# Attention with query chunks outside and head quads inside, and each chunk's later stages placed beside the next chunk's key tiles

## What was changed

The chunk of queries becomes the outer loop of attention and the quad of heads the inner one. While one chunk's key tiles run, TensorE, at fixed key tiles, also works on the chunk before: output projection, transposes, gates, products, routing logits and counts, all in one PSUM bank (SIDE). VectorE does that chunk's normalisation, FFN, routing and slots between its evictions, and GpSimd scatters a chunk's rows in 16 indirect DMAs once its slots are there. The last chunk's side work follows the last key tile. The accumulator is one bank in place of two, with a semaphore (acc_free) from the eviction to the next iteration's first values matmul. The values of all heads lie in one buffer (VQ); the weights' ring, the shared expert's weights and some scratch have buffers of their own. The inverse square root of these chunks is made on VectorE by Newton steps in place of ScalarE's Sqrt.

```diff
-ACC = 6
+ACC, SIDE = 6, 7
+PERIOD = QUADS * NT
...
-        VQ = XNT[:, 0:2 * NT * 4 * VW].rearrange("p (b t h w) -> p b t h w", b=2, t=NT, h=4)
+        VQ = sb("VQ", [P, NT, NH, VW])
+        WRING = sb("WRING", [P, RING, HID * 3])
+        ws = sb("ws", [P, 2, HID])
+        wsd = sb("wsd", [P, 2, P])
+        ROOT = sb("ROOT", [P, 3, TPC])
+        FF = sb("FF", [P, 3, TPC * E0])
...
                     load_weights(r, r)
                 turns = 1 if i == 3 else 2
+                sp.wait_ge(AS[i - 2 if i == 3 else i - 1].out_ready, ITERS)
                 sp.wait_ge(s.scattered, 16 * NT * TOPK)
                 for r in range(RING):
...
                 s = MS[i]
-                pool.wait_ge(s.slots, 1)
                 if i == 3:
                     pool.wait_ge(SET.fill, 32)
                 for j in range(NT * TOPK):
-                    if j == NT * TOPK // 2:
-                        pool.wait_ge(s.slots, 2)
+                    if j % (TPC * TOPK) == 0:
+                        pool.wait_ge(DS.slots, j // (TPC * TOPK) + (1 if i == 3 else NCH + 1))
                     nc.gpsimd.indirect_dma_start(XD, bass.IndirectOffsetOnAxis(srow[:, j:j + 1], 0), XNW[:, j // TOPK, :],
                                                  None, bounds_check=ROWS - 1, oob_is_err=False).then_inc(s.scattered, 16)
...
+            def inverse_root(y, v):
+                h, w = ROOT[:, 0, :].bitcast(I32), ROOT[:, 1, :]
+                link(nc.vector.tensor_scalar(h, v.bitcast(I32), 1, None, ALU.logical_shift_right))
+                link(nc.vector.tensor_scalar(y.bitcast(I32), h, -1.0, 1597463007.0, ALU.mult, ALU.add))
+                for _ in range(3):
+                    link(nc.vector.tensor_tensor(w, y, y, ALU.mult))
+                    link(nc.vector.scalar_tensor_tensor(out=w, in0=w, scalar=-0.5, in1=v, op0=ALU.mult, op1=ALU.mult))
+                    link(nc.vector.scalar_tensor_tensor(out=y, in0=w, scalar=1.5, in1=y, op0=ALU.add, op1=ALU.mult))
+            def chunk_norm(c, dst, done):
+                ts_ = slice(TPC * c, TPC * c + TPC)
+                for t in range(TPC * c, TPC * c + TPC):
+                    last = nc.vector.bn_stats(st[:, t, :], X[:, t, :])
+                link(last)
+                for t in range(TPC * c, TPC * c + TPC):
+                    last = nc.vector.bn_aggr(mv[:, t, :], st[:, t, :])
+                link(last)
+                link(nc.vector.tensor_scalar(sm[:, 0, ts_], mv[:, ts_, 1], LN_EPS, None, ALU.add))
+                inverse_root(sm[:, 2, ts_], sm[:, 0, ts_])
+                for t in range(TPC):
+                    tt = TPC * c + t
+                    last = nc.vector.tensor_scalar(dst[:, t, :], X[:, tt, :], mv[:, tt, 0:1], sm[:, 2, tt:tt + 1],
+                                                   ALU.subtract, ALU.mult)
+                last.then_inc(done, 1)
...
-                def step(it):
-
-                    b = it % 2
+                def evict(it):
+                    at = AT[:, it % QUADS, :]
                     dve.wait_ge(s.out_ready, it + 1)
-                    at = AT[:, it, :]
-                    got = PS[:, ACC + b, :]
-                    nc.vector.tensor_copy(at, got).then_inc(oc, 1)
-                    nc.vector.stream_shuffle(RS, got, [HD] * 32).then_inc(oc, 1)
-                    if it < ITERS - 2:
-                        q = (it + 2) // NCH
-                        nc.vector.tensor_copy(VQ[:, b, :, :, 0:HD], V4[:, :, q, :, :]).then_inc(s.v_ready, 1)
-                    dve.wait_ge(oc, it * 4 + 2)
-                    nc.vector.reciprocal(RS, RS).then_inc(oc, 1)
-                    dve.wait_ge(oc, it * 4 + 3)
-                    nc.vector.tensor_tensor(at, at, RS, ALU.mult).then_inc(oc, 1)
-                    dve.wait_ge(oc, it * 4 + 4)
+                    nc.vector.tensor_copy(at, PS[:, ACC, :]).then_inc(s.acc_free, 1)
+                    dve.wait_ge(s.acc_free, it + 2)
+                    nc.vector.stream_shuffle(RS[:, :], at, [HD] * 32).then_inc(oc, 1)
+                    dve.wait_ge(oc, it * 3 + 1)
+                    nc.vector.reciprocal(RS[:, :], RS[:, :]).then_inc(oc, 1)
+                    dve.wait_ge(oc, it * 3 + 2)
+                    nc.vector.tensor_tensor(at, at, RS[:, :], ALU.mult).then_inc(oc, 1)
 
                 for it in range(ITERS):
-                    step(it)
-                nc.vector.tensor_copy(km[:, 7:8], AT[:, ITERS - 1, 0:1]).then_inc(s.heads_done, 1)
-                for c in range(NCH):
-                    dve.wait_ge(s.values, NCH + c + 1)
-                    last = nc.vector.tensor_tensor(X[:, TPC * c:TPC * c + TPC, :], X[:, TPC * c:TPC * c + TPC, :],
-                                                   PS[:, c, :].rearrange("p (t d) -> p t d", t=TPC), ALU.add)
-                link(last)
-                nc.vector.tensor_copy(km[:, 6:7], X[:, 0, 0:1]).then_inc(s_x_ready, 1)
+                    evict(it)
+                    c, q = it // QUADS - 1, it % QUADS
+                    if it == QUADS - 1:
+                        route_setup()
+                    if it % QUADS == QUADS - 1:
+                        after_attention(i, it // QUADS)
+                        if rope:
+                            before_routing(i, it // QUADS)
+                    elif c >= 0 and q == 0:
+                        if rope:
+                            turn_and_route(i, c)
+                        else:
+                            second_ffn(i, c)
+                            before_routing(i, c)
+                    elif c >= 0 and q == 1:
+                        if rope:
+                            place(i, c)
+                        else:
+                            turn_and_route(i, c)
+                    elif c >= 0 and q == 2 and not rope:
+                        place(i, c)
+                if not rope:
+                    second_ffn(i, NCH - 1)
+                    before_routing(i, NCH - 1)
+                turn_and_route(i, NCH - 1)
+                place(i, NCH - 1)
+            def route_setup():
+                nc.vector.tensor_copy(XNW[:, :, P + TOPK:PW], CST[:, C_DEST:C_DEST + NT * TOPK].rearrange("p (t k) -> p t k", t=NT))
+            def after_attention(i, c):
+                done = NCH if i == 4 else 0
+                xc = X[:, TPC * c:TPC * c + TPC, :]
+                dve.wait_ge(DS.out_projected, done + c + 1)
+                link(nc.vector.tensor_tensor(xc, xc, PS[:, SIDE, :].rearrange("p (t d) -> p t d", t=TPC), ALU.add))
+                if i == 1:
+                    chunk_norm(c, XNC, SF.normed)
+            def second_ffn(i, c):
+                ts_ = slice(TPC * c, TPC * c + TPC)
+                dve.wait_ge(SF.in_psum, c + 1)
+                nc.vector.tensor_copy(XNT[:, c * CH:c * CH + CH], PS[:, SIDE, :]).then_inc(SF.turned, 1)
+                lg = PS[:, SIDE, 0:TPC * E0].rearrange("p (t e) -> p t e", e=E0)
+                ge, pp, ov = (FF[:, k, :].rearrange("p (t e) -> p t e", e=E0) for k in range(3))
+                shape = [P, TPC, E0]
+                dve.wait_ge(FS.gates, c + 2)
+                link(nc.vector.tensor_reduce(sm[:, 3, ts_], lg, AX.X, ALU.max))
+                nc.vector.tensor_tensor(ge, lg, sm[:, 3, ts_].unsqueeze(2).to_broadcast(shape), ALU.subtract).then_inc(FS.shifted, 1)
+                dve.wait_ge(FS.exps, c + 2)
+                link(nc.vector.tensor_reduce(sm[:, 4, ts_], pp, AX.X, ALU.add))
+                link(nc.vector.reciprocal(sm[:, 5, ts_], sm[:, 4, ts_]))
+                link(nc.vector.tensor_tensor(ge, pp, sm[:, 5, ts_].unsqueeze(2).to_broadcast(shape), ALU.mult))
+                link(nc.vector.tensor_scalar(ov, ge, TOP_P, None, ALU.is_gt))
+                link(nc.vector.tensor_reduce(sm[:, 6, ts_], ov, AX.X, ALU.add))
+                nc.vector.tensor_scalar(sm[:, 7, ts_], sm[:, 6, ts_], -0.5, 0.5 * E0, ALU.mult, ALU.add)
+                link(nc.vector.scalar_tensor_tensor(out=sm[:, 4, ts_], in0=sm[:, 6, ts_], scalar=0.5,
+                                                    in1=ge[:, :, 1], op0=ALU.mult, op1=ALU.mult))
+                link(nc.vector.tensor_tensor(sm[:, 3, ts_], sm[:, 7, ts_], ge[:, :, 0], ALU.mult))
+                for r in range(2):
+                    dve.wait_ge(FS.products, NT // 2 + 2 * c + r + 1)
+                    for e in range(2):
+                        for k in range(2):
+                            t = TPC * c + 2 * r + k
+                            last = nc.vector.scalar_tensor_tensor(
+                                out=X[:, t, :], in0=PS[:, SIDE, 2 * P * k + P * e:2 * P * k + P * e + P],
+                                scalar=sm[:, 3 + e, t:t + 1], in1=X[:, t, :], op0=ALU.mult, op1=ALU.add)
+                        if e == 0:
+                            link(last)
+                    last.then_inc(FS.banks_free, 1)
+                dve.wait_ge(FS.banks_free, NT // 2 + 2 * c + 2)
+            def before_routing(i, c):
+                ts_ = slice(TPC * c, TPC * c + TPC)
```

(213 more changed lines are left out.)

240 lines of the change are left out of this document (101 added, 139 removed).

## The program it belongs to

```python
def reference(...):
    x = x + 0.5 * _L0_ffn_ref(_layernorm(x), gate_W, expert_W, out_W)      # stage 0
    x = x + _L0_attn_ref(_layernorm(x), Wq, bq, Wk, bk, Wv, bv, Wo, bo)    # stage 1
    x = x + 0.5 * _L0_ffn_ref(_layernorm(x), gate_W, expert_W, out_W)      # stage 2
    x = x + 0.5 * _L1_ffn_ref(_layernorm(x), centroids, wg, wu, wd, ...)   # stage 3
    x = x + _L1_attn_ref(_layernorm(x), Wqkv, bqkv, Wout, bout)            # stage 4
    x = x + 0.5 * _L1_ffn_ref(_layernorm(x), centroids, wg, wu, wd, ...)   # stage 5

def _L0_ffn_ref(x, gate_W, expert_W, out_W):
    p = softmax(x @ gate_W.T)                      # 8 gates
    scale = (how many gates are over 0.3, by slot) * p
    return (sum over e of scale[:, e] * (x @ expert_W[e].T)) @ out_W.T

def _L1_ffn_ref(xf, ...):
    shared = silu(xf @ sg) * (xf @ su) @ sd
    xn = xf / norm(xf)
    the 4 best of 8 groups by xn, then the 4 best experts within them; gates = softmax(top_scores)
    pos = cumsum(onehot(expert), over all tokens) - 1     # place of the row in its expert's buffer
    keep = pos < capacity
    rows are scattered to [expert, pos]; h = silu(buf @ wg) * (buf @ wu); out = h @ wd
    each token adds up its four rows, weighted by its gates
```

## The kernel as it stood

| | TensorE | VectorE | ScalarE | GpSimd |
|---|---|---|---|---|
| busy, whole span (us) | 1387.2 | 591.9 | 1107.9 | 312.5 |
| share of the span | 75% | 32% | 60% | 17% |
| busy from 1100 to 1360 us | 239.30 | 50.53 | 260.00 | 0.00 |

### Profiler output for the unedited kernel

The page is one execution under the profiler, slowest core; times in us unless marked ns, Lnnn a source line. Parts: engine busy times, 40 slices in busy tenths (PEclk is TensorE's granted clock), DMA queues, the critical chain, the costliest instruction groups (busy, mean ns, idle before and its releaser), DMA issues.

```text
span 1859.5 us, 23017 instructions
## 1 busy us (share of the span) xinstructions
PE 1387.2 (75%) x8556; PEld 523.8 (28%) x8556; DVE 591.9 (32%) x1564; ACT 1107.9 (60%) x1424; POOL 312.5 (17%) x326
## 2 busy tenths in 40 slices
PE   5649999999999631688815599999999983349881
PEld 4301111111114511566612011111111132136661
DVE  6712121221213770233367121221212137113335
ACT  2449999999996200122203599999999950102220
POOL 0000000000000057355510000000000002735552
PEclk8779999999999666899958799999999995669996
DMA  6480000000000111245333700000000001114543
GB/s 241 127 215 1 1 1 1 1 1 1 1 1 1 43 35 37 80 133 143 96 137 74 203 1 1 1 1 1 1 1 1 1 1 61 44 49 137 138 130 122
DMA packets 100457, 105.15 MB, mean 57 GB/s; under 512 B 13753, under 2 KB 84999, under 8 KB 100112
## 3 DMA queue, kind: packets, MB, share of 16 engines
q1 hardware_dynamic: 89840, 88.51, 16.7%
q0 software_dynamic: 10240, 13.31, 2.1%
q10 hardware_dynamic: 288, 2.10, 0.3%
HBM read 65.74 MB, written 44.11 MB: 59 GB/s over the span
## 4 chain that ended last, share of the span: by engine, by line
ACT 51%; PE 17%; DVE 11%; issue 7%; another core or an unknown queue 7%; DMA 4%; SPq 2%; POOL 0%; POOLq 0%; ACTq 0%; DVEq 0%
ACT RB L1061 50%; PE PS L1365 4%; PE PS L1377 3%; DVE X L929 2%; PE PS L1300 2%; DMA RB<-expert_rows 1%; PE PS L1157 1%; PE PS L1326 1%; DVE X L580 1%; SPq L338 1%; PE PS L1354 1%; DVE st L536 1%; DMA Qt<-q_parts 1%; PE PS L1312 1%
## 5 line engine op out<-in xcount | busy, mean ns | idle before, releaser
L1061 ACT ACTIVATE RB<-PS 128x1024 f32<-128x1024 f32 x1024 | 940.1, 1814 | 52.3 <-PE PS L1238 52.3
L1249 PE MATMUL PS<-RB,XNT 128*9 128x512 f32 x4096 | 537.4, 597 | 1.1 <-ACT RB L1061 1.1
L1238 PE MATMUL PS<-Qt,Kt 50*128 50x512 bf16 x2048 | 401.1, 390 | 117.5 <-issue 42.8
L492 POOL DMA_INDIRECT expert_rows<-RA,gsl x128 | 126.5, 988 | 1328.6 <-DVE gsl L845 1290.2
L1238 PEld LDWEIGHTS PS<-Qt,Kt 50*128 50x128 bf16 x2048 | 97.7, 93 | 705.8 <-ACT RB L1061 661.2
L741 DVE COPY RA<-PS 128x512 f32<-128x512 f32 x32 | 22.1, 692 | 804.0 <-PE PS L1249 804.0
L1076 ACT ACTIVATE RB<-PS 128x320 f32<-128x320 f32 x128 | 56.1, 439 | 276.8 <-PE PS L1365 174.8
L501 POOL DMA_INDIRECT weighted_terms<-RB,DI x192 | 183.1, 954 | 190.2 <-issue 125.6
L1365 PE MATMUL PS<-RB 128*128 128x320 f32 x512 | 163.9, 459 | 6.8 <-DVE RB L908 6.2
L747 DVE RECIPROCAL XNT<-XNT 128x512 f32<-128x512 f32 x32 | 107.1, 3348 | 0.1
L1365 PEld LDWEIGHTS PS<-RB 128*128 128x128 f32 x512 | 93.1, 194 | 49.2 <-DVE RB L908 14.5
(11 more groups left out here) (203 smaller groups left out, 882.7 us busy)
## 6 DMA issues: line engine op xcount, KB each, us to landing
RB<-expert_rows SPq DMA_DIRECT2D x64, 204.0 KB
RB<-in_L_ffn_wg_dram SPq DMA_DIRECT2D x64, 128.0 KB
RB<-in_L_ffn_wu_dram SPq DMA_DIRECT2D x64, 128.0 KB
RB<-in_L_ffn_wd_dram SPq DMA_DIRECT2D x64, 128.0 KB
RB<-weighted_terms SPq DMA_DIRECT2D x16, 512.0 KB, 7.0
expert_rows<-Z SPq DMA_DIRECT2D x1, 6528.0 KB, 19.9
Qt<-q_parts SPq DMA_DIRECT2D x32, 200.0 KB
Kt<-k_parts SPq DMA_DIRECT2D x32, 192.0 KB
```

The lines of the kernel that those rows point to most:

```text
L492: nc.gpsimd.indirect_dma_start(XD, bass.IndirectOffsetOnAxis(srow[:, j:j + 1], 0), XNW[:, j // TOPK, :], None, bounds_check=ROWS - 1, oob_ ...
L1061: nc.scalar.activation(PR[:, n % PRING, :], PS[:, slot:slot + 2, :].rearrange("p a b -> p (a b)"), ACT.Exp).then_inc(s.exps, 1)
L1238: last = nc.tensor.matmul(PS[:, 2 * (n % RSLOT) + side, :], Kt[r0:r0 + Q_ROWS, pair, P * kt:P * kt + P], Qt[r0:r0 + Q_ROWS, it, p, :], sta ...
L1249: last = nc.tensor.matmul(PS[32 * j:32 * j + VW, ACC + it % 2, :], VQ[:, it % 2, kt, j, :], PR[:, (2 * m + j // 2) % PRING, CH * (j % 2):C ...
```

## Timing with the edit

The edit saved 4.4% of the run time.

The changed kernel takes 1779.47 us (1772.99 to 1783.17, 8 runs) beside 1861.49 us for the kernel before on the same chips: a ratio of 0.9559, 95% interval 0.9539 to 0.9579. It is faster by 82 us, and 174 were forecast. The profiled execution has a span of 1783.9 us, 75.6 us under that of before.

The account below looks back on a forecast made before the run. ScalarE's exponentials were taken to set the pace within attention, with nothing overlapping them between attention and experts. 1858 us less 188 for the tails plus 12 lost inside attention gave 1682, stated as 1684 us; range 1655 to 1735.

Parts of the forecast that it names:

- The failed step: Scatters inside attention: the old stall began after over 36 us of a series, new series last 20 us each.
- the stall in the kernel before: Behind the long scatter series: TensorE, ScalarE and VectorE stood for 42.5 us; its going away is part of the gains.
- The strongest rival in the prediction: Beside attention, six scatter series stall engines 42.5 us each, adding 255 us, about 1939 us; chance of slower 0.04.
- The tails: Between each attention and its experts: 175.6 us falls to 75 and 146.8 to 60, gains of 101 and 87.
- The projection of the last chunk: Behind the second attention: output projection of the one chunk left there, put at 4 us.
- The shared expert: Behind the second attention, beside 16 scatters of 20 us in all: about 27 us, so the longer of the two.
- The side work inside attention: Late evictions hold the single accumulator and side matmuls eat TensorE's slack: 2 us on each of six chunks, 12 us.

## Looking back

### Why the prediction was wrong

**The main cause: dense series of scatters stall the engines beside them, and the change puts six of them into attention.** The forecast had 1684 us; it measured 1779. Each of the six iterations of attention that has a series of 16 scatters, one per 1.27 us, took 41.7 to 42.9 us; with all scatters moved behind attention, and nothing else, the same iterations took 28.0 to 29.3 us. That is 80.9 us for the six (13.3 to 13.7 each). With the scatters beside attention at least three key tiles (5.5 us) apart, and 21 that found no room there left for the end, the kernel took 1708.6 us in place of 1779.5: 71 us back. Indirect DMAs with every index out of bounds stalled the attention nearly as much (39.9 to 42.7 us per iteration), and writes of zeros by GpSimd not at all.

**The failed step: the scatter series were put at nothing inside attention, because each lasts 20 us and the stall in the kernel before began when its series had run for over 36.** That stall, 42.5 us in the tail beside a series of 64 scatters, was seen, but its onset was taken for a time that a series must last. Beside the exponentials the onset was 6.7 to 7.1 us after the first scatter in all six series (for example 345.66 against 338.81 us, 481.84 against 475.09, 618.26 against 611.54), and the exponentials had their pace back 2.6 to 2.8 us after the last scatter's end. The onset is not a constant in the tail either: with all 64 scatters of a stage behind attention, TensorE and VectorE stood from 19 us after the first one in the first tail, and from 17 in the second. In the 36 us that follow the first scatter in the kernel before's second tail, TensorE was busy for 19.1 and ScalarE for 5.6; in attention they are busy for 27.3 and 29.0 of 29 us; whether that is what moves the onset was not tested. The strongest rival in the prediction had the right mechanism, at 42.5 us for each series; it measured 13.5. A rival with the right mechanism and an uncertain size belonged in the middle of the range: six stalls of up to the length of a series, 20 us, add up to 120 us, and half of that would have put the forecast at 1744, still 35 us short.

**The tails: right in kind, a little too large.** The time from the output projection's start, within 0.2 us of the last eviction, to the experts was forecast to fall from 175.6 to 75 us and from 146.8 to 60; from the last eviction it fell from 175.4 to 81.9 and from 146.6 to 65.6, 174.5 us in sum where 188 were forecast. The projection of the last chunk took 6.60 and 5.50 us where 4 stood in the sum. The shared expert was the longer of the two last branches, as forecast: from the last chunk's slots (its first scatter, 694.21 and 1553.17 us) to the experts it took 29.9 and 30.8 us, where 27 stood in the sum. The same stall may be part of that: VectorE waited 6.0 and 7.7 us there with nothing in the profile that released it, beside and behind the last 16 scatters. No run isolated it.

**The side work inside attention: 28 us where 12 were in the sum.** With all scatters behind attention the two attentions still took 16.3 and 11.4 us more between first and last eviction than before. The trace names two parts. Where the output projection stands, TensorE's 1.16 us for each of four token tiles do not quite fit into the time that it has left beside the key tiles, and ScalarE has three gaps of 0.34 us. Where VectorE does the FFN and the norm ahead of routing, it reaches the eviction late, and the one accumulator holds TensorE. These are rows of the timeline of the kernel with spaced scatters, first VectorE's, then TensorE's and ScalarE's:

```profile
283.45 1.25 DVE L843 SCALAR_TENSOR_TENSOR X<-PS,sm,X 128x128 f32<-128x128 f32 x4 [4.36 <-PE PS L1409]
...
292.24 0.69 DVE L768 COPY RA<-PS 128x512 f32<-128x512 f32 x1
...
292.99 1.90 PE L1368 MATMUL PS<-RB,VQ 128*9 128x512 f32 x8 [2.24 <-DVE RA L768]
...
295.46 1.94 ACT L1169 ACTIVATE RB<-PS 128x1024 f32<-128x1024 f32 x2 [2.42 <-PE PS L1357]
```

VectorE had waited for the FFN's products until 283.45 us; its work on them, the norm and both Newton chains lasted until 292.2, and the eviction that TensorE waited for came only then. Late evictions and lost slack are what the prediction named, at 2 us per chunk; it measured 4.6 (27.7 / 6). How it splits between the two parts was not isolated by a run.

**The sum as measured:** tails -174.5, scatter stalls +78.5, side work +27.7, the starts of the two attentions -7.2: together -75.5, and the spans differ by 75.6 us. The stalls stand here with the 78.5 us by which the two attentions shrank when the scatters were moved behind them; the six stalled intervals alone give 80.9, as the intervals right behind them were 0.2 us shorter, and one other 1.6. What carried the gain is that a chunk's work really lies under the exponentials; with the scatters spaced out it is 1708.6 us, 25 us from the forecast.

### What to carry to other kernels

When work is moved beside a busy stage, look up in the old profile what it did to its neighbours there, and put a price on that in the new place; a threshold read from one other stretch does not make it free. Here a stall for the whole length of six series would have given 120 us, and nothing was put down for it; 78.5 were measured. Waits in a trace that "issue" or "remote" ends, on several engines at once, and that stop when a series of DMAs stops, are the sign of it in this case. Indirect DMAs from GpSimd that have slack can be paced from the stage beside them: here a wait on the exponentials' semaphore, one per three key tiles, gave 71 us. And side work on the engine that frees an accumulator should be cut so that it ends before the next eviction is due.

### What the runs showed of the hardware

- A series of indirect DMAs by GpSimd, one per 1.27 us, let ScalarE run four exponentials of 1.02 us in 16 us, though the scores of the exponential that followed were there 5 us before it began. The stall began 6.7 to 7.1 us after the first scatter and ended 2.6 to 2.8 us after the last one's end. One per 5.5 us had no effect (28.88 us busy of 29).
- The rows' traffic is not needed for it: with no row written the DMA queue carried 0.01 MB at 1.3% of the 16 engines, in place of 1.12 MB at 11.5%, and six iterations grew by 10.7 to 13.4 us. It carried 512 packets for 16 DMAs either way. The Trainium skill, "DMA: Bandwidth & Descriptors", section "The descriptor swizzle", says that for a transfer of 1 MiB each of the 16 engines gets, besides its data, one completion descriptor on the read and one on the write side. The trace agrees with one of the two: with the rows written, 256 of the 512 packets are under 512 B, one per DMA and engine, and the other 256 have the rows' bytes.
- Late fetching of instructions is a rival that no run isolated. The Trainium skill, "Runtime: NRT & Kernel Launch", section "Instruction fetch mechanics", says that engines refill in blocks of 16 KiB through DMA queues of their own, the next block while the current one runs. The trace agrees on the size for one such queue (62 packets, 1.02 MB); on the other the packets have half of it (29, 0.24 MB). It shows three instruction packets between 338 and 347 us, then none up to 372, though the engines ran again from 361.66. In the second attention's first series, from 1191.57 us, the same stall came with no instruction packet at all between the first scatter and 1217 us; it began at 1198.64 and ended at 1214.47. So neither its start nor its end needs a fetched block. What in the issue or completion of the DMAs holds the other engines stays open: no run here separated the two, and none tried a spacing between 1.27 and 5.5 us.
